# One buffer for the normalised tile, and the last stage in whole rows instead of pieces of 512 columns

### What is the reference?

```python
def _layernorm(x, axis=-1, eps=1e-5):
    m = jnp.mean(x, axis=axis, keepdims=True)
    v = jnp.var(x, axis=axis, keepdims=True)
    return (x - m) / jnp.sqrt(v + eps)

# S4: K from a small state-space model (length L = 4096), then a causal convolution
y = jnp.fft.irfft(jnp.fft.rfft(u, n=n) * jnp.fft.rfft(K, n=n), n=n)[..., :L]
return y + D[0] * u

# FFN: x @ kernel + bias, and two rank-32 products
return base_out + (SCALING * delta).astype(base_out.dtype)

x = L0_attn_u
x = x + _layernorm(S4(_layernorm(x)))
x = x + _layernorm(FFN(_layernorm(x)))
```

### Which lines change?

Four things change. `n1c`, the second buffer of the normalised tile, goes, and with it the second set of statistics; the first normalisation of a tile now also waits for all TensorE work issued so far. Small constants and temporaries of the setup get tiles of their own instead of slices of `p3b` and `fstage`. The early loads of `x1` go. The last stage loads a whole tile of `x1` into `xb[0]` and of `f` into `xb[1]`, after the previous tile's `y` has been stored, normalises and adds it with one instruction each, and stores it with one DMA.

```diff
-        n1c = e(nc.sbuf_tensor("n1c", [P, D], BF16))
-        p3b = [e(nc.sbuf_tensor(f"p3b{i}", [P, 512], F32)) for i in range(4)]
-        kt = [p3b[0][:, 32 * i:32 * i + 32] for i in range(16)]
+        kt = [e(nc.sbuf_tensor(f"kt{i}", [P, 32], F32)) for i in range(16)]
...
-        def ln_finalize(st, n_elems, t_s1tok, t_q1tok, a_guard=None):
-            guards = [st.get("_ra"), a_guard]
-            W("vector", [t_s1tok, t_q1tok] + [g for g in guards if g is not None])
+        def ln_finalize(st, n_elems, t_s1tok, t_q1tok):
+            W("vector", [t_s1tok, t_q1tok, pr.now("scalar")])
...
-            t_n1_tok[t_i] = E("scalar", lambda s, xbt=xbt, st=st, nb=nb: s.activation(
-                out=nb[:, :], in_=xbt[:, :], func=AF.Identity, bias=st["nbias"][:, :], scale=st["rstd"][:, :]))
+            W("scalar", [t_nb1, pr.now("tensor")] + ([t_ldbs] if t_i == 0 else []) + (n1b_guard if t_i == 0 else []))
+            t_n1 = E("scalar", lambda s, xbt=xbt: s.activation(
+                out=n1b[:, :], in_=xbt[:, :], func=AF.Identity, bias=st1["nbias"][:, :], scale=st1["rstd"][:, :]))
...
-        for tpf in range(min(2, TT)):
-            t_x1pf[tpf] = DMA("sync", f"x1i{tpf % 2}", lambda s, tpf=tpf: s.dma_start(
-                out=xb[tpf % 2][:, :], in_=x1_scr[P * tpf:P * tpf + P, :]))
...
                 if oc == 7:
                     t_i = t2
+                    war = [t_p1v, t_p1a, t_x1store[TT - 1], t_x1store[TT - 2]]
+                    war += [t_fst[o2 * TT + t_i] for o2 in range(8)]
+                    if t_i >= 1:
+                        war.append(t_yst[t_i - 1])
+                    W("sync", war)
+                    t_x1l = DMA("sync", "x1in", lambda s, t_i=t_i: s.dma_start(
+                        out=xb[0][:, :], in_=x1_scr[P * t_i:P * t_i + P, :]))
+                    t_fl = DMA("sync", "fin", lambda s, t_i=t_i: s.dma_start(
+                        out=xb[1][:, :], in_=f_scr[P * t_i:P * t_i + P, :]))
...
-                    for pc in range(8):
-                        i3 = t_i * 8 + pc
-                        sl = i3 % 4
-                        fbuf = p3b[sl]
-                        war = [t_frow_all]
-                        if i3 >= 4:
-                            war.append(p3_stt[i3 - 4])
...
-                        W("sync", war)
-                        t_fl = DMA("sync", f"fi{sl}", lambda s, t_i=t_i, pc=pc, fbuf=fbuf: s.dma_start(
-                            out=fbuf[:, :], in_=f_scr[P * t_i:P * t_i + P, 512 * pc:512 * pc + 512]))
-                        W("scalar", [t_nbf, t_fl])
...
-                        p3_stt[i3] = E("vector", lambda v, t_i=t_i, pc=pc, fbuf=fbuf: v.scalar_tensor_tensor(
...
-                        W("sync", [p3_stt[i3]])
-                        p3_yst[i3] = DMA("sync", f"yo{i3 % 4}", lambda s, t_i=t_i, pc=pc: s.dma_start(
...
+                    t_rf, t_nbf = ln_finalize(stf, D, t_fs, t_fq)
+                    W("scalar", [t_nbf, t_fl])
+                    t_lnf = E("scalar", lambda s: s.activation(
+                        out=xb[1][:, :], in_=xb[1][:, :], func=AF.Identity, bias=stf["nbias"][:, :], scale=stf["rstd"][:, :]))
+                    W("vector", [t_lnf, t_x1l] + ([t_yst[t_i - 1]] if t_i >= 1 else []))
+                    t_add = E("vector", lambda v, t_i=t_i: v.scalar_tensor_tensor(
+                        out=ya[:, :], in0=xb[0][:, :], scalar=nall[:, t_i:t_i + 1], op0=OP.add,
+                        in1=xb[1][:, :], op1=OP.add))
+                    W("sync", [t_add])
+                    t_yst[t_i] = DMA("sync", "yout", lambda s, t_i=t_i: s.dma_start(
+                        out=y_out[P * t_i:P * t_i + P, :], in_=ya[:, :]))
+        W("sync", [t_yst[TT - 1]])
```

More of the change, by code:

```diff
@@ L207, in build_nc @@
         ct_s = e(nc.sbuf_tensor("ct_s", [NS, 2], F32))
-        vc_s = None
+        vc_s = e(nc.sbuf_tensor("vc_s", [NS, NS * 2], F32))
         bp_s = e(nc.sbuf_tensor("bp_s", [1, NS], F32))
-        bpb = None
+        bpb = e(nc.sbuf_tensor("bpb", [NS, NS], F32))
         bvec = e(nc.sbuf_tensor("bvec", [NS, 2], F32))
         vmat = e(nc.sbuf_tensor("vmat", [NS, 8], F32))
-        tmp641 = None
+        tmp641 = e(nc.sbuf_tensor("tmp641", [NS, NS], F32))
         sstep = e(nc.sbuf_tensor("sstep", [1, 1], F32))
@@ L220, in build_nc @@
         gr_s = e(nc.sbuf_tensor("gr_s", [P, NL], F32))
-        kt = [p3b[0][:, 32 * i:32 * i + 32] for i in range(16)]
[L223 to L244, removed]
+        kt = [e(nc.sbuf_tensor(f"kt{i}", [P, 32], F32)) for i in range(16)]
+        cc = [e(nc.sbuf_tensor(f"cc{i}", [P, 32], F32)) for i in range(6)]
+        arre = e(nc.sbuf_tensor("arre", [P, 32], F32))
+        arim = e(nc.sbuf_tensor("arim", [P, 32], F32))
+        c2re_s = e(nc.sbuf_tensor("c2re_s", [P, 32], F32))
+        c2im_s = e(nc.sbuf_tensor("c2im_s", [P, 32], F32))
+        fft_s = {nm: e(nc.sbuf_tensor(nm + "_s", [NS, NS], F32))
+                 for nm in ["Fre", "Fim", "Fimneg", "TWre", "TWim", "Gre", "Gimneg"]}
+        arm_re = e(nc.sbuf_tensor("arm_re", [NS, NS], F32))
+        arm_im = e(nc.sbuf_tensor("arm_im", [NS, NS], F32))
+        Are = e(nc.sbuf_tensor("Are", [NS, NS], F32))
+        Aim = e(nc.sbuf_tensor("Aim", [NS, NS], F32))
+        Bre = e(nc.sbuf_tensor("BreT", [NS, NS], F32))
+        Bim = e(nc.sbuf_tensor("BimT", [NS, NS], F32))
+        Btre = e(nc.sbuf_tensor("Btre", [NS, NS], F32))
+        Btim = e(nc.sbuf_tensor("Btim", [NS, NS], F32))
         kmatb = e(nc.sbuf_tensor("kmatb", [NS, NS], BF16))
         kmatbT = e(nc.sbuf_tensor("kmatbT", [NS, NS], BF16))
-        wh_s = [fstage[0][0:1, :], fstage[1][0:1, :]]
+        wh_s = [e(nc.sbuf_tensor(f"wh_s{i}", [1, 512], F32)) for i in range(2)]
         b128 = e(nc.sbuf_tensor("b128", [P, 32], F32))
@@ L256, in build_nc @@
         st1 = stat_site("st1")
-        st1b = stat_site("st1b")
         sta = stat_site("sta")
@@ L330, in build_nc @@
         W("vector", [t_bpb])
-        t1 = E("vector", lambda v: v.tensor_tensor(out=tmp641[:, :], in0=bass.AP(p3b[3], 384, [[512, NS], [2, NS]]), in1=bpb[:, :], op=OP.mult))
+        t1 = E("vector", lambda v: v.tensor_tensor(out=tmp641[:, :], in0=bass.AP(vc_s, 0, [[NS * 2, NS], [2, NS]]), in1=bpb[:, :], op=OP.mult))
         W("vector", [t1])
         t_bre = E("vector", lambda v: v.reduce_sum(out=bvec[:, 0:1], in_=tmp641[:, :], axis=AX))
-        t2 = E("vector", lambda v: v.tensor_tensor(out=tmp641[:, :], in0=bass.AP(p3b[3], 385, [[512, NS], [2, NS]]), in1=bpb[:, :], op=OP.mult))
+        t2 = E("vector", lambda v: v.tensor_tensor(out=tmp641[:, :], in0=bass.AP(vc_s, 1, [[NS * 2, NS], [2, NS]]), in1=bpb[:, :], op=OP.mult))
         W("vector", [t2])
@@ L671, in ln_finalize @@
             g = E("scalar", lambda s: s.activation(out=st["rstd"][:, :], in_=st["rstd"][:, :], func=AF.Sqrt))
-            st["_ra"] = g
             W("vector", [g])
@@ L685, in build_nc @@
         xb1_guard = [t_rdim, t_cb1, t_cb2] + gb_toks
[L687 to L698, removed]
-            xbt = xb[t_i % 2]
[L700 to L704, removed]
+        last_convevac = None
+        last_ptrb_evac = None
+        last_axmm = None
+        for t_i in range(TT):
+            xbt = xb[t_i % 2]
+            war = [t_x1store[t_i - 2]] if t_i >= 2 else ([t_ksum_done, t_bacc, t_bbcast] if t_i % 2 == 0 else [t_rdim, prev_ev])
+            if t_i == 0:
+                war += xb0_guard
+            if t_i == 1:
+                war += xb1_guard + [t_ksum_done]
             W("sync", war)
@@ L708, in emit_load_ln1 @@
             W("vector", [t_uload[t_i]] + (trv_guard if t_i == 0 else []))
-            t_rs = E("vector", lambda v, xbt=xbt, st=st: v.tensor_scalar(
+            t_rs = E("vector", lambda v, xbt=xbt: v.tensor_scalar(
                 out=trv[:, :], in0=xbt[:, :], scalar1=1.0, scalar2=None, op0=OP.mult, op1=OP.add,
-                accum_out=st["s1"][:, :]))
+                accum_out=st1["s1"][:, :]))
             W("scalar", [t_uload[t_i]] + (tra_guard if t_i == 0 else []))
-            t_sq = E("scalar", lambda s, xbt=xbt, st=st: s.activation(
-                out=tra[:, :], in_=xbt[:, :], func=AF.Square, accum_out=st["q1"][:, :]))
@@ L726, in emit_convtransp @@
-        def emit_convtransp(t_i):
-            nb = n1bufs[t_i % 2]
-            evs = []
-            for r in range(4):
-                b = r % 2
-                toks = [t_n1_tok[t_i], ptrb_last[b]]
+            t_sq = E("scalar", lambda s, xbt=xbt: s.activation(
+                out=tra[:, :], in_=xbt[:, :], func=AF.Square, accum_out=st1["q1"][:, :]))
+            t_r1, t_nb1 = ln_finalize(st1, D, t_rs, t_sq)
+            W("scalar", [t_nb1, pr.now("tensor")] + ([t_ldbs] if t_i == 0 else []) + (n1b_guard if t_i == 0 else []))
@@ L732, in emit_convtransp @@
+            t_n1 = E("scalar", lambda s, xbt=xbt: s.activation(
+                out=n1b[:, :], in_=xbt[:, :], func=AF.Identity, bias=st1["nbias"][:, :], scale=st1["rstd"][:, :]))
+            ev_toks = []
```

(105 more changed lines are left out.)

### What does the profiler show before the change?

How to read it: one execution, slowest core, us unless ns; L and a number is a source line. 1 busy time by engine, 2 the same in 40 slices (tenths; PEclk the granted TensorE clock), 3 DMA queues, 4 the chain that set the end, 5 groups by cost and what they waited for, 6 DMA issues and landing times.

```text
span 1980.9 us, 13850 instructions; the slowest of 8 cores (1967.3 to 1980.9 us)
## 1 busy us (share of the span) xinstructions
PE 945.7 (48%) x4229; PEld 423.5 (21%) x4229; DVE 438.6 (22%) x826; ACT 309.7 (16%) x434; POOL 167.4 (8%) x313
## 2 busy tenths in 40 slices
PE   6350000736647356374589999999999000000000
PEld 1000000322323223132233443344334000000000
DVE  1322640243342433423301101100110111111111
ACT  2400000232222322313201101100110111111111
POOL 0011011000000000000012222222222000000000
PEclk9999999958668587685788998898989555555555
DMA  0003446021020220202155655565555333333332
GB/s 7 1 11 65 68 78 123 1 85 75 11 85 1 85 85 1 85 1 85 43 129 100 101 78 97 103 89 87 104 97 71 85 119 114 122 114 120 117 98 88
DMA packets 82715, 149.86 MB, mean 76 GB/s; under 512 B 18519, under 2 KB 51848, under 8 KB 78752
## 3 DMA queue, kind: packets, MB, share of 16 engines
q0 software_dynamic: 41248, 45.82, 16.8%
q1 hardware_dynamic: 41394, 103.15, 15.6%
HBM read 137.08 MB, written 52.23 MB: 96 GB/s over the span
## 4 chain that ended last, share of the span: by engine, by line
PE 45%; DMA 22%; DVE 15%; ACT 8%; issue 6%; SPq 2%; DVEq 1%; POOL 1%; ACTq 0%; POOLq 0%
PE pffn L897 23%; PE pconv L763 13%; DMA p3b<-f_scr 11%; DMA f_scr<-fstage 4%; ACT p3b L950 3%; DVE ya L960 2%; DVE xb L794 2%; DVE trv L801 2%; DVE trv L709 2%; PE ptrb L823 2%; DMA n1b<-lora_b 2%; DMA trv<-lora_a 1%; PE pax L834 1%; DVE n2fm L827 1%; PE ptrb L738 1%
## 5 line engine op out<-in xcount | busy, mean ns | idle before, releaser
L897 PE MATMUL pffn<-wbuf,n2fm 128*128 128x512 bf16 x2048 | 464.8, 391 | 5.5 <-DMA wbuf<-wk 5.5
L763 PE MATMUL pconv<-tband,xfmt 128*128 128x512 bf16 x1152 | 263.5, 393 | 8.5 <-DVE xfmt L742 8.5
L897 PEld LDWEIGHTS pffn<-wbuf,n2fm 128*128 128x128 bf16 x2048 | 204.3, 100 | 265.6 <-issue 38.5
L892 POOL DMA_DIRECT2D wbuf<-wk x256 | 135.2, 529 | 1061.7 <-PE pffn L897 1050.2
L914 DVE TENSOR_SCALAR_CACHE_REDUCE fstage<-pffn 128x512 f32<-128x512 f32 x64 | 44.3, 692 | 499.0 <-PE pffn L903 484.3
L763 PEld LDWEIGHTS pconv<-tband,xfmt 128*128 128x128 bf16 x1152 | 115.4, 101 | 154.6 <-issue 28.4
L960 DVE SCALAR_TENSOR_TENSOR ya<-xb,nall,p3b 128x512 f32<-128x512 f32 x64 | 48.1, 751 | 358.4 <-ACT p3b L950 358.4
L918 ACT ACTIVATE tra<-fstage 128x512 bf16<-128x512 f32 x64 | 40.3, 629 | 525.2 <-DVE fstage L914 521.3
L950 ACT ACTIVATE p3b<-p3b,stf_nbias,stf_rstd 128x512 f32<-128x512 f32 x64 | 52.0, 813 | 349.7 <-DMA p3b<-f_scr 349.7
L738 PE MATMUL ptrb<-idsb,n1b 128*128 128x128 bf16 x128 | 14.8, 307 | 147.6 <-ACT n1b L723 146.6
L775 ACT ACTIVATE tra<-ya 128x512 bf16<-128x512 f32 x64 | 40.3, 629 | 273.5 <-DVE ya L770 267.1
(11 more groups left out here) (232 smaller groups left out, 617.0 us busy)
## 6 DMA issues: line engine op xcount, KB each, us to landing
wbuf<-wk POOLq DMA_DIRECT2D x256, 128.0 KB, 3.1
xb<-u SPq DMA_DIRECT2D x8, 2048.0 KB, 11.7
x_scr<-xb SPq DMA_DIRECT2D x8, 2048.0 KB, 7.1
xb<-x_scr SPq DMA_DIRECT2D x8, 2048.0 KB, 9.2
f_scr<-fstage SPq DMA_DIRECT2D x64, 256.0 KB, 2.6
p3b<-f_scr SPq DMA_DIRECT2D x64, 256.0 KB, 3.2
y<-ya SPq DMA_DIRECT2D x64, 256.0 KB, 2.3
n1b<-lora_b POOLq DMA_DIRECT2D x16, 256.0 KB, 4.2
```

The lines of the kernel that those rows point to most:

```text
L763: tg = E("tensor", lambda t, g=g, ij=ij, j0=j0: t.matmul(out=pconv[g % 3][:, :], lhsT=xfmt[:, 128 * ij:128 * ij + 128], rhs=tband[:, j0:j0 ...
L892: t_wload[kg] = DMA("gpsimd", f"wload{kg % 4}", lambda g, f=f, oc=oc, kg=kg: g.dma_start(out=wbuf[kg % 4][:, :], in_=wk[128 * f:128 * f + ...
L897: tlast = E("tensor", lambda t, f=f, t2=t2, kg=kg: t.matmul(out=pffn[t2][:, :], lhsT=bass.AP(n2fm, TOK * f + P * t2, [[FC * TOK, P], [1, P]]),
```

### What were the times without the change?

| | |
|---|---|
| time, median of 3 runs | 1981.87 us (1979.23 to 1982.12) |
| the profiled execution's own time | 1983.03 us |
| its span on the slowest core (core 1) | 1980.9 us |
| spans of the eight cores | 1967.3 to 1980.9 us |
| TensorE matmuls busy | 945.7 us (48%) |
| VectorE busy | 438.6 us (22%) |
| ScalarE busy | 309.7 us (16%) |
| DMA moved | 149.86 MB, mean 76 GB/s |

### What did the forecast say?

The prediction took the last stage to be bound by latency, SyncE issuing piece by piece in order. Eight tiles at 31 us make 248 us against 442, giving back about 194: 1981.9 - 194 = 1788 us, between 1762 and 1822.

### Faster or slower?

The edit saved 9.8% of the run time.

The changed kernel takes 1787.59 us (median of 10 runs) against 1982.39 us for the kernel before in the same comparison: a ratio of 0.9019, 95% interval 0.9008 to 0.9030. The medians are over all runs, and executions slowed by a lower clock on one die are left out of the ratios. The profiled execution took 1788.2 us; its span on the slowest core, here core 7, is 1786.7 us.

What follows compares the result with a forecast made beforehand.

Steps and rivals of the forecast that it cites:

- the convolution stage and the setup as zero: Convolution stage and setup: second normalised buffer removed, a few waits and small tiles added; counted as zero time.
- The terms of the sum: Last stage, one tile as a serial chain: 29.9 us, with issues and semaphores 31 us; eight tiles 248 us against 442.
- The loads: Last stage, each tile: two 2 MB loads back to back, 14.5 us for the pair.
- The normalisation and the add: Last stage, each tile: whole-row normalisation 3.8 us and whole-row add 4.5 us.
- The store: Last stage, each tile: one 2 MB store, 7.1 us.
- hides behind the store of `y`: Last stage: the evacuation and the statistics hide behind the store and the loads, adding nothing to the sum.
- The reading of the stage before: Last stage before: latency-bound, SyncE loading, waiting and storing piece by piece; 442 us, 55 us for each of eight tiles.
- The strongest way to the other side: Last stage: transfers scale as 256 KB pieces do, 78 us a tile, kernel near 2160 us; slower given 0.02.

### Why was the prediction right?

The forecast was 1788 us, and 1787.6 us were measured.

**The main cause.** Before the change, the last stage was a chain of 64 round trips. SyncE issued the load of a piece of `f` (128x512, 256 KB) only behind the store of the piece before, which waited for the add, which waited for the normalisation and the load: 6.0 us a piece in the mean. ScalarE sat idle for 349.7 us before its pieces, put down to these loads. The change makes eight round trips of the same bytes, each 31.6 us for a whole tile. The stage shrank from 442.5 to 249.9 us, 192.6 us, and the kernel by 194.8 us (medians 1982.39 and 1787.59, ratio 0.9019). When the unchanged pieces were only issued up to four ahead, the kernel took 1763.8 us (ratio 0.8875), so the serial order and not the size of the pieces was what made the stage long.

**The stage alone moves the time.** The forecast counted the convolution stage and the setup as zero. With the last stage alone replaced the kernel took 1791.0 us, ratio 0.9027 (0.9004 to 0.9051), the same as the whole change within the interval. The early loads of `x1` were dropped in that run too, so their worth by itself was not measured. The last stage's first load came 5.6 us earlier to 1.3 us later than before on the eight cores; with the pieces issued ahead, where nothing in front of the stage was changed, it moved by 5.2 us earlier to 10.4 us later, so this is scatter as far as the runs show.

**The terms of the sum.** The forecast added up one tile: two 2 MB loads back to back, the normalisation, the add, the 2 MB store, and 1 us for issues and semaphores. The loads were forecast at 14.5 us from two such loads at the start of the projection; they took 12.8 to 14.8 us over the eight tiles, 13.9 us in the mean. The normalisation and the add were forecast from the same shapes elsewhere in the kernel at 3.8 and 4.5 us and took 3.80 and 4.48 us. The store was forecast at 7.1 us and took 7.6 us in the median; the next loads follow its issue by 8.4 to 8.9 us, since they also wait for the next tile's last 256 KB of `f`, whose store is issued 0.8 us later and lands 0.4 to 1.2 us after `y`. The forecast had said that bringing this last piece of `f` out to HBM hides behind the store of `y`, and it does but for that remainder. The sum was 31 us and 31.6 us were measured: loads that were shorter by 0.6 us and a store term that was longer by 1.6 us partly cancel, so the last microseconds of the agreement are luck.

**The reading of the stage before was a little too simple.** The 55 us of a tile were put down to piece round trips alone. Over the stage these are 383 us. The other 59 us are waits for the store of a tile's last 256 KB of `f`: in six of the eight tiles it was issued 0.5 us behind a 2 MB load of `x1` and landed in 8.8 to 10.1 us; without that load ahead it landed in 2.0 and 2.4 us. In the changed kernel this store stands behind the 2 MB store of `y` instead and lands in 7.5 to 8.0 us, but the next loads have to wait for `y` anyway. So the sum did not suffer, yet the two waits have different remedies: issuing pieces ahead left this one in place (10 us of each 29 us tile). Issuing the store ahead of the `x1` load was not tried.

**The strongest way to the other side** was that transfers take time in proportion, eight times a piece for a whole row, which would have ended near 2160 us. A 2 MB load landed in 9.0 us and not in 8 x 3.2 = 26 us. Inside the changed kernel, with `f` loaded in eight pieces back to back, the pair of loads took 14.6 us against 14.3 us in the same tile, and the kernel 1797.2 us (ratio 0.9058), some 8 us more: a piece pays its 3.2 us in full only when somebody waits for it before the next is issued. The Trainium skill, "DMA: Bandwidth & Descriptors", in its anatomy of one DMA on the GpSimd path, gives a fixed cost of about 2.0 us for each DMA and a part that grows with the bytes. The loads here are issued by SyncE, and this trace agrees in kind: 256 KB took 3.2 us to load, and eight times as much 9.0 us. The Trainium skill's advice in the rules for kernel authors of "DMA: Bandwidth & Descriptors", to coalesce many small transfers into one large one, is one remedy. Here it was not the better one: 256 KB pieces in flight together gave 1763.8 us against 1787.6 us for whole rows, in a kernel that also fetched `x1` ahead.

### What carries over to other kernels?

When an engine's idle time is put down to a load, look at what stands in front of the load in the issuing queue: a load that is issued behind the store of the same round turns several buffers into one. Price a larger transfer by rows of that size and in that company (here two 2 MB loads issued together), not by multiplying the small one. Whole-row transfers and pieces issued ahead both remove the round trips; the second also keeps loading, computing and storing at once.

### What did the runs show of the hardware that had not been expected?

A small store issued just behind a large load on the same queue landed only after it: 256 KB took 8.8 to 10.1 us behind 2 MB, landing 0.6 to 1.3 us after that load, and 2.0 to 2.4 us without. Whether another queue would have spared it the wait was not tried. With up to four 256 KB loads under way at once a load took 4.5 us in the median, against 3.2 us for one at a time, while the rate over a tile went from 113 to 224 GB/s at the same bytes. And a 256 KB load took 4.4 to 5.7 us in place of 3.2 us in six tiles each of cores 0 and 1, by the two cores' own times just as the other of the two loaded 2 MB; that these loads were the cause was not tested.
